# Gathering source rows once per group of edges into a ring, in a two-layer graph attention kernel

## The chip, the cores and the metric

The kernel runs on one core of a Trainium2 chip. The metric is the device time of one execution in microseconds. A core has five engines with queues of their own: TensorE (PE in the rows, with PEld for its weight loads), VectorE (DVE), ScalarE (ACT), GpSimd (POOL) and SyncE (SP), and 16 DMA engines that all queues share. A q behind an engine's name in a row (DVEq) means its sequencer: register, branch and semaphore instructions.

## What is computed

A graph has 6250 nodes with 128 features and 206,250 edges, sorted by destination, each with 64 attributes. Two graph attention layers follow each other, each with a layer norm and a relu ahead and a residual behind. Cut to what matters (`xl`, `xr` and `ee` are projections by weights):

```
# layer 0 ("gatv"), 4 heads of 32
msg = xl[src] + xr[dst] + ee              # one row for each edge
score = einsum('ehc,hc->eh', leaky_relu(msg, 0.2), att)
ex = exp(score - segment_max(score, dst)[dst])
out = segment_sum(ex / segment_sum(ex, dst)[dst] * xl[src], dst)
# layer 1 ("gat"), 8 heads of 16
e = leaky_relu(a_s[src] + a_d[dst], 0.2)
p = exp(e - segment_max(e, dst)[dst])
out = segment_sum(p / segment_sum(p, dst)[dst] * xw[src], dst)
```

In both layers the source row of every edge (`xl[src]`, or `xw[src]` with `a_s[src]`) is read from a table in HBM by index. That is the gather.

## The kernel before

**Groups, windows and steps.** The sorted edges are cut into 538 groups of 384 (`GS` = 3 tiles of 128). The nodes are cut into 49 windows of 128. A step is a pair of group and window that touch: 538 + 49 - 1 = 586 steps, padded to 590. A group that crosses from one window into the next is in two steps, so it is worked on twice with other edges masked. `step_tables` (line 116) finds the group and the window of each step on the device and makes tables by step: `t.groups`, `t.wins`, the source index `t.src_k`, the place of the destination in the window `t.rel_k`, and some for the running maximum.

**Batches.** Five steps (`NG`) are a batch of 15 tiles (`G`); 118 batches make a layer. Buffers of a batch exist three times (`RING`): `idx`, `place`, `rows`, `hot`, `val`, and `attrT` in gatv. `edges` (line 575) is written once for both layers (`lay.edge` is true for gatv). Each engine runs its own loop over batches (`run`, line 660: three batches written out, a hardware loop of three batches a turn, the rest written out), and semaphores tie the loops together.

**GpSimd** (`gather`, line 686) issues, for each batch, 15 indirect DMAs of 128 rows each into `rows[slot]`. Before the batch it waits for `staged`; before every third gather it waits on `val_made`, that the step which used these rows three batches ago has weighed them.

**SyncE** (`load`, line 701) loads the reset rows of a batch, in gatv also the edge attributes: it reads five group numbers into registers, waits for `msg_made` of the batch three before, issues five loads of `attrT`, waits for `agg_made`, and issues five loads into `val`.

**ScalarE** (`stage`, line 727) waits until the gathers of the slot's earlier batch have landed, then copies the batch's indices and places. Its other work makes the one-hot matrices of the steps (`off_nodes`, `one_hot`, `keep_turned`), the relu and the exponentials.

**TensorE** goes step by step (`batch`, line 901): the messages of a step two ahead, the transpose of a one-hot three ahead, the sums of a step two batches behind (`sums`), and at steps 1 to 3 of each batch a hand-over with DVE for the running maximum of the batch before: `turn_scores` and `turn_ends` in step 1, `turn_inits` in step 2, `turn_tops` in step 3.

**DVE** (`batch`, line 1119) works on three batches at once: `b` is scored, `c` is one behind, `cc` two behind. At the start of a batch it reads the windows of the coming accumulations into registers (`windows`, line 1084, six words). Then for each of five steps q, in this order: `add_rows` of the next step (gatv; messages plus gathered rows), `add_sums` of cc (the accumulation into `t.acc`, line 1082), a piece of the running maximum of c, `weigh`, another piece (`scan_tiles` at q = 0), `reduce`. At q = 4 of a batch gat has `scores_gat` (line 966), which adds the gathered scores. `weigh_rows` (line 1065) multiplies gathered rows by their probabilities: steps 0 to 2 of c at q = 3 and 4, steps 3 and 4 of cc at q = 0 and 1. It is the last reader of the rows and signals `val_made`. The wait for the gathers of a batch stands in `add_rows` at its first step (line 947) in gatv and in `scores_gat` (line 973) in gat:

```
dve.wait_ge(gathered[b.slot], (b.turn + 1) * G * 16)
```

## Time and profile before

| | us |
|---|---|
| median of 3 timed runs | 5159.47 |
| lowest and highest | 5157.5, 5164.57 |
| the profiled execution | 5166.9 |
| its span, first to last instruction | 5164.1 |

| busy in the span | us | share |
|---|---|---|
| PE | 3505.6 | 68% |
| POOL | 3472.1 | 67% |
| DVE | 3209.0 | 62% |
| PEld | 3055.6 | 59% |
| ACT | 2928.6 | 57% |

The shares are means over stages with different limits. Some 200 us of tables and projection stand at the start, then comes the edge loop of gatv up to about 2580 us, some 260 us of merging, graph norm and the second projection, the edge loop of gat from 2841 to about 5080 us, and a short end. The two loops are read each for itself. "Waited for" rows give an engine's idle time by what ended it; "issue" stands for time in which the engine waited for nothing that the profile shows, which can be its own sequencer at work.

### The profile page before, as it was taken

To read this page: it belongs to the slowest core of one execution; us is meant where nothing else is said; L and a number is where in the kernel's file an instruction comes from. 1 tells how busy PE (TensorE), PEld (TensorE's weight loads), DVE (VectorE), ACT (ScalarE), POOL (GpSimd) and SP (SyncE) were. 2 spreads that over 40 slices of the span, in tenths; PEclk is the share of its full clock that TensorE was granted. 3 is DMA by queue.
4 is the path that set the end of the run, shared out by engine and by line. 5 is a ranking of instruction groups with operands and counts; after the bars stand their busy time and mean duration, and the time that the engine had idled before them with its cause. 6 is when DMAs were issued, how large, how long until landed. Compare 5 with 4: busy or idle time off the path is not lost. (4 is left out here: it accounts for less than half of the span.)

```text
span 5164.1 us, 98644 instructions
## 1 busy us (share of the span) xinstructions
PE 3505.6 (68%) x22378; PEld 3055.6 (59%) x22379; DVE 3209.0 (62%) x9587; ACT 2928.6 (57%) x8557; POOL 3472.1 (67%) x3607
## 2 busy tenths in 40 slices
PE   1588888888888888888844566666665555555551
PEld 1377777777777777777732455555554444444441
DVE  3577777777777777777775445455555545455556
ACT  1366666666666666666512655555566555555560
POOL 1377777777777777777500777777777777777772
PEclk7799999999999999999856677777777777777775
DMA  3344444444444444444413222222222222222224
GB/s 73 87 99 100 104 101 105 102 102 98 106 98 104 99 106 98 105 99 104 74 45 87 60 59 59 59 59 59 59 59 59 59 59 59 59 59 59 59 59 87
DMA packets 464766, 411.42 MB, mean 80 GB/s; under 512 B 312033, under 2 KB 401988, under 8 KB 464728
## 3 DMA queue, kind: packets, MB, share of 16 engines
q0 software_dynamic: 118400, 261.43, 23.2%
q1 hardware_dynamic: 346328, 149.58, 11.3%
q8 instruction: 13, 0.21, 0.0%
q14 instruction: 25, 0.20, 0.0%
HBM read 394.58 MB, written 16.11 MB: 80 GB/s over the span
## 5 line engine op out<-in xcount | busy, mean ns | idle before, releaser
L694 POOL DMA_INDIRECT gatv_rows<-table,gatv_idx x1770 | 1750.5, 989 | 593.5 <-issue 505.9
L694 POOL DMA_INDIRECT gat_rows<-table,gat_idx x1770 | 1675.5, 947 | 539.7 <-issue 533.0
L893 PE MATMUL gatv_agg<-gatv_val,gatv_hot 128*128 128x201 f32 x3540 | 756.1, 352 | 234.5 <-DVE acc L1082 231.2
L851 PE MATMUL gatv_msg<-we,gatv_attrT 128*128 128x132 f32 x3540 | 795.6, 309 | 70.7 <-ACT gatv_hotT L769 47.7
L893 PEld LDWEIGHTS gatv_agg<-gatv_val,gatv_hot 128*128 128x128 f32 x3540 | 619.2, 201 | 257.4 <-issue 256.9
L853 PE MATMUL gatv_msg<-xr,gatv_hotT 128*128 x3540 | 739.4, 293 | 0.0
L893 PE MATMUL gat_agg<-gat_val,gat_hot 128*128 128x144 f32 x3540 | 700.6, 348 | 1.4 <-DVE acc L1082 1.4
L851 PEld LDWEIGHTS gatv_msg<-we,gatv_attrT 128*128 128x128 f32 x3540 | 590.5, 206 | 126.9 <-issue 48.9
L893 PEld LDWEIGHTS gat_agg<-gat_val,gat_hot 128*128 128x128 f32 x3540 | 634.9, 248 | 5.5 <-issue 2.0
L751 ACT ACTIVATE gat_hot<-iota,gat_place 128x128 f32<-128x128 f32 x1770 | 577.7, 390 | 68.6 <-PE gat_agg L893 57.1
L950 DVE TENSOR_TENSOR gatv_mes<-gatv_msg,gatv_rows 128x396 f32<-128x396 f32 x590 | 330.1, 559 | 433.8 <-DMA gatv_rows<-table,gatv_idx 391.6
L751 ACT ACTIVATE gatv_hot<-iota,gatv_place 128x128 f32<-128x128 f32 x1770 | 575.0, 388 | 30.9 <-DVE gatv_attrT L931 16.0
L853 PEld LDWEIGHTS gatv_msg<-xr,gatv_hotT 128*128 128x128 f32 x3540 | 588.3, 207 | 0.0
L774 ACT ACTIVATE gatv_mes<-gatv_mes 128x384 f32<-128x384 f32 x590 | 307.1, 520 | 450.1 <-DVE gatv_mes L950 447.3
L828 PE MATMUL gat_hotT_ps<-ident,gat_hot 128*128 128x128 f32 x1770 | 412.6, 356 | 60.7 <-ACT gat_hot L758 44.1
L1082 DVE TENSOR_TENSOR acc<-gat_agg,acc 128x144 f32 x590 | 179.9, 305 | 391.5 <-PE gat_agg L893 256.4
L863 PE MATMUL gat_mx<-ident,gat_score 128*120 128x128 f32 x118 | 51.9, 440 | 541.2 <-DVE gat_score L980 541.2
L975 DVE TENSOR_TENSOR gat_raw<-gat_raw,gat_rows 128x120 f32<-128x120 f32 x118 | 43.7, 370 | 587.1 <-DMA gat_rows<-table,gat_idx 586.9
L769 ACT ACTIVATE gatv_hotT<-gatv_hotT_ps 128x384 f32<-128x384 f32 x590 | 284.5, 482 | 204.9 <-PE gatv_hotT_ps L828 201.3
L758 ACT ACTIVATE gatv_hot<-gatv_hot,ones 128x384 f32<-128x384 f32 x590 | 358.0, 607 | 0.1
L758 ACT ACTIVATE gat_hot<-gat_hot,ones 128x384 f32<-128x384 f32 x590 | 357.7, 606 | 0.1
L732 ACT ACTIVATE gat_idx<-src_k 128x15 int32 (+1 forms) x119 | 25.5, 214 | 584.8 <-DMA gat_rows<-table,gat_idx 580.9
(292 smaller groups left out, 6206.9 us busy)
## 6 DMA issues: line engine op xcount, KB each, us to landing
gatv_attrT<-in_attrT SPq DMA_DIRECT2D x590, 96.0 KB
gatv_val<-in_attr SPq DMA_DIRECT2D x590, 96.0 KB
gatv_rows<-table,gatv_idx POOLq DMA_INDIRECT x1770
gat_rows<-table,gat_idx POOLq DMA_INDIRECT x1770
gat_res<-resets_r SPq DMA_DIRECT2D x118, 60.5 KB
gatv_res<-resets_r SPq DMA_DIRECT2D x118, 30.2 KB
table<-gatp_stage SPq DMA_DIRECT2D x7, 476.0 KB, 3.1
gatm_own<-table POOLq DMA_DIRECT2D x7, 476.0 KB, 4.4
```

Of the source, the lines that this page charges most:

```text
L694: pool.indirect_dma_start(rows[b.slot][:, j, :], None, lay.table, bass.IndirectOffsetOnAxis(idx[b.slot][:, j:j + 1], 0)).then_inc(gathered ...
L751: ins = act.activation(hot[b.slot][:, s, :], t.iota[:, :], ACT.Abs, bias=place[b.slot][:, s:s + 1])
L758: act.activation(part, part, ACT.Relu, scale=-1.0, bias=t.ones[:, 0:1]).then_inc(hot_made, 1)
L769: act.activation(hotT[step_slot(b, q)][:, :], hotT_ps[:, 0:GS * P], ACT.Copy).then_inc(hotT_made, 1)
L774: act.activation(part, part, ACT.Relu).then_inc(relu_made, 1)
L828: ins = pe.transpose(hotT_ps[:, j * P:(j + 1) * P], hot[b.slot][:, q * GS + j, :], t.ident[:, :])
L851: pe.matmul(out, attrT[b.slot][:, s * P:(s + 1) * P], t.we_full[:, :, :].rearrange("k h r -> k (h r)"), start=True, stop=False)
L853: ins = pe.matmul(out, turned_hot[:, j * P:(j + 1) * P], dst, start=False, stop=True)
L863: pe.transpose(mx[0:HG, 0:P], score[c.slot][:, :, :].rearrange("p h g -> p (h g)"), t.ident[:, :]).then_inc(turned, 1)
L893: ins = pe.matmul(agg[q % 2][:, 0:VW], hot[c.slot][:, s, :], val[c.slot][:, s, :], start=j == 0, stop=j == GS - 1)
L950: dve.tensor_tensor(mes[step_slot(b, q)][:, :, :].rearrange("p a r -> p (a r)"), msg[step_slot(b, q)][:, 0:GS * RW], rows[b.slot][:, q * G ...
L1082: dve.tensor_tensor(a, agg[q % 2][:, 0:VW], a, ALU.add).then_inc(added, 1)
```

## The change

The source rows of each group are gathered once, in the order of the groups, into a ring of 24 groups (`NR`), 4 groups (`CG`, 12 gathers) a load, 135 loads a layer (`LOADS`). The ring is one tile, `rows`. Indices come from `t.src`, loaded from the input as they are, so `t.src_k`, `srcr`, `srcf` and the index copies on ScalarE go. GpSimd's loop over the loads is written out. Before a load it waits until the steps that used the slot have weighed their rows (`t.frees`, read eight at a time into registers); after the fourth gather of a load it waits until the load before has landed, and says so by the semaphore `landed` (`confirm`).

A step finds its group's place in the ring in a table (`t.slots`, one for each layer since the rows have different widths) and the number of the load it needs in another (`t.lands`); both travel as three extra columns of `dst_rows` through `step_tables`. DVE reads them at the start of each batch into registers: five places for `weigh_rows`, five for `add_rows` or `scores_gat`, one load number, and uses the places as computed addresses. In gatv it waits for `landed` at the start of the batch, in gat in `scores_gat`, where the one addition of gathered scores for 15 tiles becomes five of 3 tiles.

In gatv, `attrT` changes from three buffers of a batch to five of a step: SyncE waits for `msg_made` of the same step one batch before ahead of each load, and the loads into `val` are issued one batch later than before, after the `attrT` loads of the next batch.

```diff
+CG = 4
+SLOTS = 6
+NR = SLOTS * CG
+LOADS = -(-GROUPS // CG)
...
-            for rows, table, done in ((dstr, io.dst_rows, rows_dst), (srcr, io.src_rows, rows_src)):
-                for c in range(KC):
-                    pool.indirect_dma_start(rows[:, c, :], None, table,
-                                            bass.IndirectOffsetOnAxis(group_i[:, c:c + 1], 0)).then_inc(done, 16)
+            for c in range(KC):
+                pool.indirect_dma_start(dstr[:, c, :], None, io.dst_rows,
+                                        bass.IndirectOffsetOnAxis(group_i[:, c:c + 1], 0)).then_inc(rows_dst, 16)
...
+            sp.dma_start(t.src[:, :], io.src).then_inc(tabs_in, 16)
...
+                sp.wait_ge(rows_dst, 16 * KC)
+                for i in range(3):
+                    sp.dma_start(io.tab_i[2 + i, :].rearrange("(c p) -> p c", p=P), dstr[:, :, GE + i]).then_inc(tabs_out, 16)
...
-            dve.wait_ge(rows_src, 16 * KC)
-            step(dve.tensor_copy(srcf[:, :, :], srcr[:, :, :]))
...
-        rows = [sb(f"rows{i}", [P, G, RW]) for i in range(RING)]
+        rows = sb("rows", [P, NR * GS * RW])
...
-            attrT = [sb(f"attrT{i}", [P, G * P]) for i in range(RING)]
+            attrT = [sb(f"attrT{i}", [P, GE]) for i in range(NG)]
...
-            def gather(b):
-                pool.wait_ge(staged, b.no + 1)
-                settle(pool)
-                for j in range(G):
-                    if b.reuses and j % GS == 0:
-
-                        pool.wait_ge(val_made, (b.no - RING) * NG + j // GS + 1)
-                        settle(pool)
-                    pool.indirect_dma_start(rows[b.slot][:, j, :], None, lay.table,
-                                            bass.IndirectOffsetOnAxis(idx[b.slot][:, j:j + 1], 0)).then_inc(gathered[b.slot], 16)
-
-            run(pool, gather)
+            def confirm(load):
+
+                slot, turn = load % SLOTS, load // SLOTS
+                pool.wait_ge(gathered[slot], (turn + 1) * 16 * GS * CG if load < LOADS - 1 else turn * 16 * GS * CG + 16 * GS * (GROUPS - load * CG))
+                pool.nop(nofuse=True).then_inc(landed, 1)
+
+            frees = []
+            for load in range(LOADS):
+                slot = load % SLOTS
+                if load >= SLOTS:
+
+                    if (load - SLOTS) % 8 == 0:
+                        n = min(8, LOADS - load)
+                        frees = nc.values_load_multi_w_load_instructions(
+                            t.frees[0:1, load - SLOTS:load - SLOTS + n], engines=(mybir.EngineType.Pool,), min_val=1,
+                            max_val=GROUPS + WINDOWS)[1]
+                    pool.wait_ge(val_made, frees[(load - SLOTS) % 8])
+                    settle(pool)
+                for k in range(load * CG * GS, min((load + 1) * CG, GROUPS) * GS):
+                    at = k % (NR * GS) * RW
+                    pool.indirect_dma_start(rows[:, at:at + RW], None, lay.table,
+                                            bass.IndirectOffsetOnAxis(t.src[:, k:k + 1], 0)).then_inc(gathered[slot], 16)
+                    if load and k == load * CG * GS + 3:
+                        confirm(load - 1)
+            confirm(LOADS - 1)
...
+                    c = behind(b, 1)
+                    if b.exists():
+                        groups = groups_of(b.no * NG)
+                        for q in range(NG):
+                            if b.some_before:
+                                sp.wait_ge(msg_made, (b.no - 1) * NG + q + 1)
+                                settle(sp)
+                            sp.dma_start(attrT[q][0:DE, :], io.attrT[:, bass.ds(groups[q] * GE, GE)]).then_inc(attrs_in[q], 16)
+                    if c:
+                        groups = groups_of(c.no * NG)
+                        if c.reuses:
+                            sp.wait_ge(agg_made, (c.no - RING + 1) * NG)
+                            settle(sp)
+                        for q in range(NG):
+                            sp.dma_start(val[c.slot][:, q * GS:(q + 1) * GS, ATTR:ATTR + DE],
+                                         io.attr[bass.ds(groups[q] * GE, GE), :].rearrange("(j p) d -> p j d", p=P)).then_inc(vals_in[c.slot], 16)
...
-                    act.wait_ge(gathered[b.slot], b.turn * G * 16)
                     act.wait_ge(hot_made, (b.no - RING + 1) * NG)
-                act.activation(idx[b.slot][:, :], t.src_k[:, bass.ds(b.no * G, G)], ACT.Copy)
...
-                if q == 0:
-                    dve.wait_ge(gathered[b.slot], (b.turn + 1) * G * 16)
...
-                                  rows[b.slot][:, q * GS:(q + 1) * GS, :].rearrange("p g r -> p (g r)"), ALU.add).then_inc(msg_added, 1)
+                                  rows[:, bass.ds(at, GS * RW)], ALU.add).then_inc(msg_added, 1)
...
-                dve.wait_ge(gathered[b.slot], (b.turn + 1) * G * 16)
+                dve.wait_ge(landed, land)
+                settle(dve)
                 dve.wait_ge(msg_added, b.no + 1)
-                dve.tensor_tensor(raw[:, :, :], raw[:, :, :], rows[b.slot][:, :, :].rearrange("p g (h r) -> p g h r", r=R)[:, :, :, C],
-                                  ALU.add).then_inc(joined, 1)
+                for q in range(NG):
+                    part = raw[:, q * GS:(q + 1) * GS, :]
+                    dve.tensor_tensor(part, part, rows[:, bass.ds(at[q], GS * RW)].rearrange("p (g h r) -> p g h r", h=H, r=R)[:, :, :, C],
+                                      ALU.add).then_inc(joined, 1)
...
+            def slots_of(step, n):
+                return nc.values_load_multi_w_load_instructions(
+                    t.slots[0 if edge else 1][0:1, bass.ds(step, n)], engines=(DVE,), min_val=0, max_val=(NR - 1) * GS * RW,
+                    skip_runtime_bounds_check_because="places in the ring")[1]
+
+            def landing(step):
+                return dve.value_load(t.lands[0:1, bass.ds(step, 1)], min_val=1, max_val=LOADS)
...
                 wins = windows(cc.no * NG, NG + bool(c)) if cc else windows(0, 1) if c else [0]
+                weighed = slots_of(cc.no * NG + 3, NG) if cc else [0, 0] + list(slots_of(0, 3)) if c else [0] * NG
+                if b.exists():
+                    new = slots_of(b.no * NG + edge, NG)
+                    land = landing(b.no * NG + NG - 1 + edge)
+                    if edge:
+                        dve.wait_ge(landed, land)
+                        settle(dve)
+                else:
+                    new = [0] * NG
```

## Rows read from the trace of the kernel before

**Rows 1.** Gathered rows in gat: count, duration ns min/median/max, first and last start us.
```profile
L694 POOL DMA_INDIRECT gat_rows<-table,gat_idx x1770: 941/947/1164, 2841.1 to 5055.0; - x197
...
L975 DVE TENSOR_TENSOR gat_raw<-gat_raw,gat_rows x118: 365/370/411, 2864.6 to 5064.5; 128x120 f32<-128x120 f32 x118
```

**Rows 2.** Timeline in gat: start us, duration us, instruction, idle before and what ended it.
```profile
4003.74 0.95 POOL L694 DMA_INDIRECT gat_rows<-table,gat_idx  x1 [0.30 <-issue]
...
4006.27 0.37 DVE L975 TENSOR_TENSOR gat_raw<-gat_raw,gat_rows 128x120 f32<-128x120 f32 x1 [5.50 <-DMA gat_rows<-table,gat_idx]
```

**Rows 3.** Waits in gat, 2900 to 5000 us: total us, times, longest us.
```profile
ACT gat_idx L732 <- DMA gat_rows<-table,gat_idx: 566.7, 111, 5.7
DVE gat_raw L975 <- DMA gat_rows<-table,gat_idx: 553.2, 111, 5.6
...
DVE acc L1082 <- PE gat_agg L893: 246.6, 217, 2.4
DVE acc L1082 <- issue: 125.7, 112, 1.6
...
POOL gat_rows L694 <- DVE gat_val L1071: 6.7, 22, 0.3
```

**Rows 4.** Gathered rows in gatv, as in rows 1.
```profile
L694 POOL DMA_INDIRECT gatv_rows<-table,gatv_idx x1770: 941/947/1627, 200.9 to 2543.3; - x197
L950 DVE TENSOR_TENSOR gatv_mes<-gatv_msg,gatv_rows x590: 548/554/573, 224.7 to 2567.1; 128x396 f32<-128x396 f32 x197
```

**Rows 5.** The page's costliest group: count, busy us, mean ns, idle before.
```profile
L694 POOL DMA_INDIRECT gatv_rows<-table,gatv_idx x1770 | 1750.5, 989 | 593.5 <-issue 505.9
```

**Rows 6.** Waits in gatv, 400 to 2400 us, as in rows 3.
```profile
DVE gatv_mes L950 <- DMA gatv_rows<-table,gatv_idx: 327.9, 99, 5.9
...
PE gatv_agg L893 <- DVE acc L1082: 192.9, 88, 4.6
...
DVE acc L1082 <- PE gatv_agg L893: 143.2, 164, 3.0
...
POOL gatv_rows L694 <- DVE gatv_val L1071: 78.7, 127, 1.9
...
DVE gatv_mes L950 <- issue: 20.8, 47, 0.7
```

**Rows 7.** Busy us by engine in a stretch of each loop, granted clock, DMA.
```profile
core 0: us, PE busy (x) PEld busy (x) DVE busy (x) ACT busy (x) POOL busy (x), PEclk, DMA share, GB/s
250.00:2490.00 2240.00, 1926.60 (x12925) 1738.17 (x12924) 1664.20 (x4946) 1469.63 (x4281) 1671.75 (x1692) 0.92 0.43 102
```

**Rows 8.** The loop line of all engines: GpSimd's branch, ns min/median/max.
```profile
L665 POOLq COMPARE_BRANCH  x76: 40/49/55, 310.5 to 5022.1; - x76
```

**Rows 9.** Register reads: DVE (mostly six words), PE (mostly five), SyncE (five).
```profile
L1085 DVEq TENSOR_LOAD <-step_rows x238: 321/1403/1432, 241.0 to 5074.8; - x119
L1085 DVEq FUSED_REGOPS  x152: 57/57/57, 300.0 to 5020.4; - x152
L1085 DVEq ALU_OP  x76: 40/40/45, 279.7 to 4983.3; - x76
...
L897 PEldq TENSOR_LOAD <-step_rows x238: 560/1233/1253, 216.3 to 5030.8; - x119
...
L707 SPq TENSOR_LOAD <-step_rows x118: 892/1448/1556, 200.5 to 2525.7; - x118
```

**Rows 10.** DVE's groups in gat, 2900 to 5000 us, as in rows 5.
```profile
L975 DVE TENSOR_TENSOR gat_raw<-gat_raw,gat_rows 128x120 f32<-128x120 f32 x111 | 41.1, 370 | 553.2 <-DMA gat_rows<-table,gat_idx 553.2
...
L1033 DVE COPY gat_fac_in<-gat_mx 128x8 f32<-128x8 f32 x112 | 17.5, 156 | 0.0
```

**Rows 11.** The gathers of the table stage and the cast behind them.
```profile
L258 DVE CAST srcf<-srcr x1: 1153/1153/1153, 44.2 to 44.2; 128x1920 f32<-128x1920 int32 x1
...
DMA to landing us min/median/max: 6.6/8.0/9.5
```

**Rows 12.** Waits at the attrT tile, all of gatv: total us, times.
```profile
DMA gatv_attrT<-in_attrT: 14.6, 13
```

More of the change, by code:

```diff
@@ L231, in _ @@
             step(dve.tensor_tensor(ends_at[:, :], ends_at[:, :], group_no[:, :], ALU.add))
+            step(dve.tensor_scalar(t.frees, ends_at[32:33, CG - 1:GROUPS:CG], 1.0, None, ALU.add), False)
             for c in range(KC):
@@ L284, in _ @@
         def _(pe):
-            for i in range(3 * KC):
+            for i in range(2 * KC):
                 what, c = divmod(i, KC)
                 if c == 0:
-                    pe.wait_ge(vec, (KEYED, KEYED, FLAGGED)[what])
+                    pe.wait_ge(vec, (KEYED, FLAGGED)[what])
                 if i >= 2:
@@ L634, in edges @@
         ENDS, INITS, GAPS = P, 3 * P, 3 * P + 8
-        gathered = [sem(f"gathered{i}") for i in range(RING)]
+        gathered = [sem(f"gathered{i}") for i in range(SLOTS)]
+        landed = sem("landed")
         resets_in = [sem(f"resets_in{i}") for i in range(RING)]
@@ L643, in edges @@
         if edge:
-            attrs_in = [sem(f"attrs_in{i}") for i in range(RING)]
+            attrs_in = [sem(f"attrs_in{i}") for i in range(NG)]
             vals_in = [sem(f"vals_in{i}") for i in range(RING)]
@@ L655, in edges @@
         val_made, agg_made, added = sem("val_made"), sem("agg_made"), sem("added")
-        PREPARED = 4 + (2 * RING if edge else 0)
+        PREPARED = 4 + (RING + NG if edge else 0)
         ATTR = RW + H
@@ L725, in _ @@
+            run(sp, load, 1)
         @block.scalar
@@ L929, in _ @@
             if edge:
-                for u in range(RING):
+                for u in range(NG):
                     dve.memset(attrT[u][DE:P, :], 0.0).then_inc(prepared, 1)
@@ L1131, in batch @@
                     if not edge and b.exists() and q == 4:
-                        scores_gat(b)
-                    after_reduce(c, cc, q)
+                        scores_gat(b, new, land)
+                    after_reduce(c, cc, q, weighed)
             if edge:
-                add_rows(FIRST, 0)
+                dve.wait_ge(landed, landing(0))
+                settle(dve)
+                add_rows(FIRST, 0, slots_of(0, 1)[0])
             run(dve, batch, 2)
```

105 lines of the change are left out of this document (48 added, 57 removed).

## The prediction

> **What bounds the kernel now.** I read the busy slices of the page first, then cut the time into its two edge loops, and asked in each what the engines wait for. In the loop of the second layer (gat) GpSimd alone sets the pace: its 1770 gathers start from 2841.1 to 5055.0 us [rows 1], which is 1.2515 us each, of which 0.95 is the instruction and 0.30 the step to the next [rows 2]. VectorE (DVE) runs 118 batches in that loop, 18.80 us each (2864.6 to 5064.5, 117 steps [rows 1]), and stands 553.2 us for gathers [rows 3]; over the 111.7 batches of that stretch of 2100 us that is 4.95 us a batch. So a batch without that wait takes DVE 13.85 us. GpSimd itself waits for DVE 6.7 us in all.
>
> In the first layer (gatv) GpSimd is nearly as full: its gathers start from 200.9 to 2543.3 [rows 4], 1.324 us each. Of this 0.989 is the mean instruction [rows 5] and 0.30 the step, so 1.29; the rest is waiting, of which 78.7 us in 2000 is for freed rows [rows 6]. The batch lasts 19.88 us (DVE's 590 additions start from 224.7 to 2567.1 [rows 4]). DVE waits 327.9 us for gathers, 3.26 a batch (100.6 batches in 2000 us), and 143.2 us for sums of TensorE (PE), 1.42 a batch [rows 6]. PE is busy 1926.6 of 2240 us and DVE 1664.2 [rows 7], 17.10 and 14.77 us a batch. In gatv there are therefore three engines close to each other: whatever GpSimd gives back, the next one takes over soon.
>
> **Fewer gathers.** The kernel before gathers 3 tiles for each of 590 steps, 1770 a layer; the new one 3 for each of 538 groups, 1614. That is 156 fewer. In gat they are worth 156 x 1.2515 = 195 us, GpSimd then needing 17.12 us a batch. In gatv GpSimd's own need is 1614 x 1.29 = 2082 us, 17.65 a batch, against 19.88 now: up to 263 us, if nothing else binds.
>
> **What GpSimd gets instead.** The Python loop over loads is unrolled: the branch goes, worth nothing, since it takes 49 ns [rows 8] and the mean spacing in gat, branches included, is that of the single gathers. The Trainium skill ("Runtime: NRT & Kernel Launch", Instruction fetch mechanics) says that a taken branch can force a fetch of code and that straight code avoids it; by that rule unrolling would gain a stall for each three batches. The trace differs: 1769 spacings of 1.2515 against the 0.95 + 0.30 of a single gather leave at most 3 us a layer for it, so the sum is the same by either. A wait for freed rows every 12 gathers takes the place of one every 3; those now cost nothing when met, the gather behind one has the same 0.30 us gap (the waits on rows of gat are 0.3 us at most [rows 3]). New is the confirm wait: after the fourth gather of a load GpSimd waits until all 12 of the load before have landed, with the next 8 gathers queued behind it, and DVE waiting for what it reports. In gat a batch's last gather starts at 4003.74 and DVE goes on at 4006.27 [rows 2], so a gather lands 2.5 us after its start; the confirm wait is reached with four gathers, 5 us, still to run. It is covered with 2.5 us to spare: I take 0, upper end 0.3 us for each of 135 loads (one step of 0.30), 40 us a layer, and no gain. Reading 8 release counts at a time, 17 times a layer, costs by the loads below about 1.9 us each: 0 if it lies beside the 8 gathers already queued, 32 us if not; I take 0.
>
> **What DVE gets: register loads.** This is the part that costs. A place in the ring is a number that DVE must read from a table: per batch five for weighing, five for adding (or scoring) and one load number. Today it reads the windows once a batch, six words, in 1.40 us at the median; one word took 0.32, the shortest [rows 9]. For five words PE shows 1.23 and SyncE 0.89 to 1.56 [rows 9]. I take 1.2, nearest to PE's, so 1.2 + 1.2 + 0.32 = 2.72 us, and 0.3 for the handling (some six register operations of 40 to 57 ns [rows 9], the wait on a register and the nop): 3.0 us a batch and layer, bounds 2.1 (0.89 twice and 0.32, no handling) and 4.0 (1.56 twice, 0.32, handling doubled). How much of the present 1.40 us shows? In gatv DVE idles 20.8 us before the first addition of a batch [rows 6], 0.2 a batch: 1.2 us are hidden behind instructions already queued. In gat it is 125.7 us before the first accumulation [rows 3], 1.1 a batch, 0.3 hidden. That cover is used up; so the new 3.0 us stand bare: DVE will stop 3.2 us at the start of a batch in gatv, 4.1 in gat. Behind them in DVE's queue is the whole batch, and PE and ScalarE (ACT) wait for that.
>
> The Trainium skill (same page and section) puts a register load at about 200 ns for each register. By that figure 11 words are an estimated 2.2 us in place of 2.72, and the forecast would be some 59 us lower in gatv; the trace has 234 ns a word for six, and I go by it.
>
> Smaller things on DVE: in gat one addition of 128x120, 0.37 us, becomes five of 128x24; the nearest rows are 0.16 (128x8) and 0.37 (128x120) [rows 10], I take 0.18 each, +0.5 us a batch (0.4 to 1.5). The computed places add a register step of 57 ns [rows 9] to ten instructions of a batch; it runs ahead beside instructions of 0.54 us, so 0.1, at most 0.9.
>
> **What these give.** In gat DVE's batch is 13.85 + 3.0 + 0.5 = 17.35 us if nothing of it is absorbed. But DVE also waits 246.6 us for sums of PE, 2.2 a batch [rows 3], and PE works on through the stop, so half of that goes: about 16.2, under GpSimd's 17.12. GpSimd stays the bound; I take off 195 less 8 for batches where the order turns, 187 (168 to 195).
> In gatv DVE has 14.77 busy + 3.2 stopped = 18.0, and I leave 0.4 of its other waits: 18.4. The gather wait of 3.26 us goes and a stop of nearly the same length comes, but in another place: now DVE stops with the accumulation of the last step behind it, and PE stands 192.9 us for that [rows 6]; after the change the stop lies between batches, where PE has nearly two steps of messages and sums that need nothing of DVE (the first that does is `turn_ends`, which waits for `scan_tiles`, at the end of the second step). So I count PE's wait and most of DVE's wait for PE as gone. (19.88 - 18.4) x 118 = 175 us. PE's need of 17.10 is at a granted clock of 0.92 [rows 7], a mix of 1.2 and 2.4 GHz, and it can only fall if PE stands less.
>
> **The rest, near nothing.** The step tables lose five gathers and one cast of 1.15 us (L258 [rows 11]) and gain three short stores and three short row loads: -1 us (within 5). The 0.8 MB index load is issued at the start, beside 80 us of table work. The edge attributes: attrT goes from three batches of buffers to five steps, and SyncE now waits step by step. PE waits 14.6 us for them in all now [rows 12]; a buffer is refilled right after its use and needed a batch later, so I see the distance grow rather than shrink: 0, within 15 us. SyncE reads its group numbers twice a batch, 1.45 us more by its own row [rows 9], with a whole batch to do it in. ACT no longer waits for gathers (566.7 us in gat [rows 3]) nor copies indices, 0.2 us a batch; not on the path.
>
> Sum on the profiled execution, 5166.9 us (span 5164.1): -187 - 175 - 1 = 4804. The three timed runs have a median of 5159.5, 7.4 lower, so 4796.
>
> **Rivals.**
> A. *The register loads replace the gather wait in gatv.* Nothing is absorbed: 19.88 - 3.26 - 0.2 + 3.2 + 0.1 = 19.7 us a batch, a gain of 21; gat 17.35, a gain of 171: 4967. For it: stop and old wait are of one size at one place. Against: 1.42 us of PE waits that have to go. Values between A and the forecast count here.
> B. *GpSimd's floor in both layers*, DVE's stop being hidden wholly: 263 + 195: 4701. For it: the deeper ring, 24 groups. Against: 14.77 + 3.2 is over 17.65 already.
> C. *Slower: the loads cost more and nothing absorbs them.* A's gain of 192 us is gone when they take 0.8 us a batch more than my 3.0 (192 / 236 batches of both layers), 3.8 us. At the upper bound of 4.0 it is 5159.5 - 192 + 236 = 5203. Against: it needs both ends at once.
> D. *The change doesn't do what it says: gathers saved come back as confirm waits.* That decides when landing takes more than the 6.3 us of five spacings. Gathers in the table stage landed after 8.0 us [rows 11]; then 1.7 us x 270 loads = 460 us on top of the forecast, 5256. Against: 2.5 us in the loop.
>
> **Chances.** Forecast 0.62 (own range 4740 to 4870), A 0.20, B 0.12, C 0.04, D 0.02. The range from 4705 to 4960 holds the forecast, most of A and B, and the bounds of the loads. Beyond 0.2% (10 us, about what a measurement can tell from no change): faster 0.94, same 0.01, slower 0.05.
>
> **What will show it.** Right: 1614 gathers a layer still 1.25 us apart in gat, about 17.2 us a batch there, DVE still waiting about 1 us a batch for landings before its small additions; in gatv some 3 us of idle on DVE at each batch start marked as issue and no longer as gathers, with 18.4 us a batch, and GpSimd waiting for freed rows. Wrong: register loads much over or under 3 us more, a gap on GpSimd before each fifth gather of a load, or PE waiting for attrT.

## The result, and the profile after

The changed kernel takes 4927.18 us (median of 4 runs, 4926.79 to 4932.46) against 5161.48 (4 runs, 5157.50 to 5164.57): a ratio of 0.9549, 95% interval 0.9532 to 0.9565, so 234 us less. The forecast was 4796 with a range of 4705 to 4960: the sign and the range held. The gain was 363 us on paper and is 239 in the profiled executions (spans 5164.1 and 4925.1).

Where the gain lies is read from first and last starts. First the rows of the changed kernel that answer to [rows 1, 4], with DVE's accumulations behind them, and below them the accumulations of the kernel before (count, duration ns min/median/max, first and last start us).

```profile
L713 POOL DMA_INDIRECT gatv_rows<-table,src x1614: 938/944/1652, 201.3 to 2435.4; - x180
L713 POOL DMA_INDIRECT gat_rows<-table,src x1614: 940/944/1387, 2771.1 to 4796.4; - x180
...
L972 DVE TENSOR_TENSOR gatv_mes<-gatv_msg,gatv_rows x590: 548/555/572, 221.4 to 2499.4; 128x396 f32<-128x396 f32 x197
...
L1000 DVE TENSOR_TENSOR gat_raw<-gat_raw,gat_rows x590: 183/199/268, 2802.7 to 4824.1; 128x24 f32<-128x24 f32 x197
...
L1107 DVE TENSOR_TENSOR acc<-gat_agg,acc x590: 287/308/310, 2823.1 to 4841.8; 128x144 f32 x197
```

```profile
L1082 DVE TENSOR_TENSOR acc<-gat_agg,acc x590: 287/308/310, 2885.8 to 5080.9; 128x144 f32 x197
```

In gat the gathers went from 2213.9 us to 2025.3, 188.6 less (forecast 187), 17.17 us a batch (13.68 gathers), 1.2556 us apart. In gatv the 590 additions went from 2342.4 us to 2278.0, 64.4 less (forecast 175): 19.34 us a batch (589 steps of five to a batch, 117.8) in place of the 18.4 of the sum. The tail grew: from the last gather to the end it was 109.1 us and is 128.7, 19.6 more, because GpSimd now ends further ahead of DVE. What lies ahead of and between the loops lost 3.3 and 2.3 us. So of the 124 us that the sum had too much, 111 are gatv and 20 the tail.

The waits of the changed kernel in gatv (400 to 2400 us, 103.4 batches) and in gat (2900 to 5000 us), which answer to [rows 6] and [rows 3]:

```profile
DVE gatv_mes L972 <- issue: 344.6, 97, 4.3
...
PE gatv_mx L892 <- DVE gatv_bwd L1014: 270.0, 104, 3.5
...
POOL gatv_rows L713 <- DVE gatv_val L1096: 174.3, 71, 5.4
...
DVE acc L1107 <- PE gatv_agg L917: 72.5, 191, 1.4
...
DVE gatv_mes L972 <- POOLq L697: 16.7, 5, 3.8
```

```profile
DVE acc L1107 <- issue: 475.1, 112, 5.1
...
PE gat_mx L892 <- DVE gat_bwd L1014: 382.2, 112, 4.8
...
DVE acc L1107 <- PE gat_agg L917: 172.3, 215, 1.7
...
DVE gat_raw L1000 <- POOLq L697: 18.1, 8, 5.7
...
POOL gat_rows L713 <- DVE gat_val L1096: 4.9, 16, 0.3
POOL gat_rows L713 <- DMA gat_rows<-table,src: 2.4, 8, 0.3
```

The gather waits of DVE (327.9 and 553.2 us before) are gone in gatv, and 18.1 us of them are left in gat. In their place DVE stands at "issue", once a batch: 344.6 + 16.7 us in gatv, 3.49 us a batch (five of these stops are put down to GpSimd's sequencer, POOLq, but are no longer than the others). PE stands behind it: it waits 270.0 us, 2.6 a batch, for DVE's scans. GpSimd, relieved, waits 174.3 us for freed rows in gatv, but next to nothing in gat. Its group over all of gatv (count, busy us, mean ns, idle before by what ended it):

```profile
L713 POOL DMA_INDIRECT gatv_rows<-table,src x1614 | 1584.7, 982 | 650.6 <-issue 472.2 <-DVE gatv_val L1096 176.5 <-DMA gatv_rows<-table,src 1.8
```

DVE's busy time in gatv is as before, 1672.41 of 2180 us, 14.83 a batch:

```profile
core 0: us, PE busy (x) PEld busy (x) DVE busy (x) ACT busy (x) POOL busy (x), PEclk, DMA share, GB/s
250.00:2430.00 2180.00, 1870.08 (x12962) 1723.78 (x12963) 1672.41 (x4964) 1434.63 (x4182) 1542.59 (x1571) 0.94 0.43 101
```

One such stop as the timeline shows it, DVE first, then PE (start us, duration us, instruction, idle before and what ended it):

```profile
1018.41 0.54 DVE L1096 TENSOR_TENSOR gatv_val<-gatv_rows,gatv_prob 128x384 f32<-128x384 f32 x1
1022.74 0.57 DVE L972 TENSOR_TENSOR gatv_mes<-gatv_msg,gatv_rows 128x396 f32<-128x396 f32 x1 [3.79 <-issue]
...
1024.30 0.39 DVE L1014 TENSOR_TENSOR_SCAN gatv_bwd<-gatv_res,gatv_mx 60x128 f32<-60x128 f32 x1
```

```profile
1020.68 1.19 PE L917 MATMUL gatv_agg<-gatv_val,gatv_hot 128*128 128x201 f32 x6
1024.84 0.21 PE L892 MATMUL gatv_mx<-ident,gatv_fwd 60*1 60x60 f32 x1 [2.96 <-DVE gatv_bwd L1014]
```

DVE has nothing from 1018.95 to 1022.74, while its sequencer reads the table. PE works on for some 3 us and then stands until the scan behind the stop is done.

What that does to DVE's own waits for PE's sums is seen when the batches of the timeline are taken one by one. The profile has the clock that TensorE was granted, and it has two levels, 1.2 and 2.4 GHz (0.50 and 1.00 in the rows). The batch above (1022.74 to 1037.59) ran at the upper level throughout. In the next one the clock fell at 1043.89, half a microsecond after PE had begun again behind its stand:

```profile
1022.74:1037.59 14.85, 12.47 (x92) 11.39 (x93) 14.68 (x44) 11.89 (x36) 11.50 (x12) 1.00 0.45 106
1043.89:1047.30 3.41, 3.41 (x16) 3.41 (x17) 3.34 (x15) 1.67 (x5) 2.67 (x3) 0.50 0.26 60
1047.30:1056.00 8.70, 8.70 (x67) 8.12 (x65) 7.38 (x21) 6.97 (x22) 5.67 (x7) 1.00 0.54 129
```

The same pair of products takes 0.39 us at the upper level and 0.64 at the lower, and DVE then waits for sums in this batch; in the batch before it waited for none:

```profile
1038.23 0.39 PE L877 MATMUL gatv_msg<-xr,gatv_hotT 128*128 x2
1044.32 0.64 PE L877 MATMUL gatv_msg<-xr,gatv_hotT 128*128 x2
```

```profile
1048.57 0.37 DVE L1107 TENSOR_TENSOR acc<-gatv_agg,acc 128x201 f32 x1 [0.37 <-PE gatv_agg L917]
1052.09 0.37 DVE L1107 TENSOR_TENSOR acc<-gatv_agg,acc 128x201 f32 x1 [0.37 <-PE gatv_agg L917]
```

All batches of the stretch (400 to 2400 us, to 2150 in the last kernel; the last two kernels are experiments below), parted by whether the clock fell in them (over 0.2 us at the lower level); means in us, a batch taken from first scan to first scan:

| kernel, batches | a batch | clock at the lower level | DVE's stop or gather wait | DVE's wait for PE's sums |
|---|---|---|---|---|
| before, with a fall: 99 of 100 | 19.89 | 3.15 | 3.50 | 1.43 |
| changed, no fall: 37 | 18.49 | 0 | 3.67 | 0 |
| changed, with a fall: 66 | 19.75 | 3.46 | 3.43 | 1.13 |
| changed, second read, no fall: 7 | 19.80 | 0.05 | 5.02 | 0 |
| changed, second read, with a fall: 88 | 20.99 | 4.14 | 4.55 | 1.25 |
| changed, read under the scans, no fall: 74 | 17.56 | 0 | 2.62 | 0 |
| changed, read under the scans, with a fall: 22 | 19.62 | 3.88 | 3.38 | 1.00 |

In the changed kernel 66 of 67 falls came within 1.8 us after PE had begun again behind that stand, and the other one during it. So the waits for sums that the change leaves in gatv lie in the batches with a fall, and in no others. (In the kernel before with fewer gathers, an experiment below, DVE waits some 0.7 us for sums in batches without a fall too: its stop stands in another place, and the clock is not all there.)

The reads themselves (sequencer of DVE: windows, two times five places, landing number; count, ns min/median/max):

```profile
L1110 DVEq TENSOR_LOAD <-step_rows x238: 309/1411/1443, 243.4 to 4836.1; - x119
...
L1115 DVEq TENSOR_LOAD <-step_rows x475: 321/1182/1203, 217.8 to 4837.3; - x159
...
L1120 DVEq TENSOR_LOAD <-step_rows x237: 305/310/574, 213.0 to 4812.5; - x119
```

The medians are those of the forecast (1.2, 1.2 and 0.32 us new, 1.40 old).

### The profile page after: what moved, and what is told of

Read it like the earlier page. It is cut to its first block and busy times, and to the rows that moved or that the text cites. A ratio compares the mean times of both kernels' runs of the same rounds, so it can differ in the third digit from the quotient of the medians.

```text
span 4925.1 us, 101791 instructions
## 1 busy us (share of the span) xinstructions
PE 3542.2 (72%) x22363; PEld 3152.4 (64%) x22364; DVE 3244.8 (66%) x10061; ACT 2840.4 (58%) x8314; POOL 3160.7 (64%) x3290
## 5 line engine op out<-in xcount | busy, mean ns | idle before, releaser
L713 POOL DMA_INDIRECT gatv_rows<-table,src x1614 | 1584.7, 982 | 650.6 <-issue 472.2
L713 POOL DMA_INDIRECT gat_rows<-table,src x1614 | 1534.6, 951 | 491.7 <-issue 484.1
L875 PE MATMUL gatv_msg<-we,gatv_attrT 128*128 128x132 f32 x3540 | 764.5, 299 | 25.1 <-ACT gatv_hotT L794 14.2
L917 PE MATMUL gat_agg<-gat_val,gat_hot 128*128 128x144 f32 x3540 | 759.2, 369 | 1.2 <-DVE acc L1107 1.2
L917 PEld LDWEIGHTS gat_agg<-gat_val,gat_hot 128*128 128x128 f32 x3540 | 692.2, 268 | 5.2 <-issue 1.8
L875 PEld LDWEIGHTS gatv_msg<-we,gatv_attrT 128*128 128x128 f32 x3540 | 563.2, 198 | 78.9 <-ACT gatv_hotT L794 41.0
L853 PE MATMUL gat_hotT_ps<-ident,gat_hot 128*128 128x128 f32 x1770 | 443.6, 378 | 58.8 <-ACT gat_hot L783 41.3
L794 ACT ACTIVATE gat_hotT<-gat_hotT_ps 128x384 bf16<-128x384 f32 x590 | 281.4, 477 | 180.5 <-PE gat_hotT_ps L853 179.1
L1096 DVE TENSOR_TENSOR gat_val<-gat_rows,gat_prob 128x384 f32<-128x384 f32 x590 | 319.0, 541 | 34.1 <-ACT gat_prob L805 33.8
L853 PE MATMUL gatv_hotT_ps<-ident,gatv_hot 128*128 128x128 f32 x1770 | 317.1, 292 | 21.5 <-ACT gatv_hot L783 21.5
```

The costliest lines, as they stand in the source:

```text
L713: pool.indirect_dma_start(rows[:, at:at + RW], None, lay.table, bass.IndirectOffsetOnAxis(t.src[:, k:k + 1], 0)).then_inc(gathered[slot], 16)
L794: act.activation(hotT[step_slot(b, q)][:, :], hotT_ps[:, 0:GS * P], ACT.Copy).then_inc(hotT_made, 1)
L853: ins = pe.transpose(hotT_ps[:, j * P:(j + 1) * P], hot[b.slot][:, q * GS + j, :], t.ident[:, :])
L875: pe.matmul(out, attrT[q][:, j * P:(j + 1) * P], t.we_full[:, :, :].rearrange("k h r -> k (h r)"), start=True, stop=False)
L917: ins = pe.matmul(agg[q % 2][:, 0:VW], hot[c.slot][:, s, :], val[c.slot][:, s, :], start=j == 0, stop=j == GS - 1)
L1096: dve.tensor_tensor(val[c.slot][:, part, 0:RW].rearrange("p g (h r) -> p g h r", r=R)[:, :, :, 0:C], rows[:, bass.ds(at, GS * RW)].rearran ...
```

## The experiments

The theory after this profile: DVE's stop for the reads is what gatv pays, more than once over, and the rest of the change did what it should. The rivals: gatv's rest belongs to GpSimd's gathers and their free rows, to the confirm wait, or to the new way of fetching the edge attributes. All runs are given with the 590 additions of gatv and the 590 accumulations of gat, each from its first start to its last, so that one layer can be told from the other; a batch is that span over 117.8. Each ratio is to the kernel before in the same series of runs, and its median there went from 5147.7 to 5165.4 us, so a difference between medians of two series is good to some 15 us.

| kernel | median us | ratio to before, 95% | gatv us (a batch) | gat us (a batch) |
|---|---|---|---|---|
| before | 5161.5 | | 2342.4 (19.88) | 2195.1 (18.63) |
| changed | 4927.2 | 0.9532 to 0.9565 | 2278.0 (19.34) | 2018.7 (17.14) |
| attributes alone | 5165.6 | 0.9996 to 1.0015 | 2339.5 (19.86) | 2194.5 (18.63) |
| before, 14 of 15 gathers | 4904.1 | 0.9483 to 0.9514 | 2232.0 (18.95) | 2041.8 (17.33) |
| before, 13 of 15 gathers | 4590.2 | 0.8873 to 0.8902 | 2076.6 (17.63) | 1894.0 (16.08) |
| changed, 11 of 12 gathers | 4890.1 | 0.9481 to 0.9513 | 2275.9 (19.32) | 1993.3 (16.92) |
| changed, a read without use | 4926.5 | 0.9555 to 0.9587 | 2279.5 (19.35) | 2016.6 (17.12) |
| changed, second read | 5245.6 | 1.0145 to 1.0179 | 2457.0 (20.86) | 2152.9 (18.28) |
| changed, read under the scans | 4785.3 | 0.9256 to 0.9286 | 2136.9 (18.14) | 2014.3 (17.10) |
| changed, aligned table | 4793.3 | 0.9298 to 0.9329 | 2153.3 (18.28) | 2014.0 (17.10) |
| aligned, 11 of 12 gathers | 4462.7 | 0.8634 to 0.8663 | 1985.7 (16.86) | 1848.8 (15.69) |
| changed, early confirm | 5034.9 | 0.9766 to 0.9799 | 2283.9 (19.39) | 2117.4 (17.97) |

**The edge attributes alone, in the kernel before.** attrT in five buffers by step, fetched a batch ahead; everything else as before.

```diff
-                    if q == 0:
-                        pe.wait_ge(attrs_in[b.slot], (b.turn + 1) * NG * 16)
+                    pe.wait_ge(attrs_in[q], (b.no + 1) * 16)
```

> The kernel before with one part of the change alone: the transposed edge attributes are kept by step (five buffers) and fetched step by step, one batch ahead in the queue of SyncE, as the changed kernel does; gathers, ring and reads of VectorE are as before. Theory: nothing, as the wait for them was 14.6 us in 13 places before; the whole 0 within 15 us. Rival (the five smaller fetches in SyncE's queue, with their register read, come late or push other fetches back): more than 30 us slower, in gatv alone.

5165.6 us against 5162.7 in the same series, ratio 1.0005: this part is worth nothing, either way.

**Fewer gathers alone, in the kernel before.** No table, no ring, no reads.

```diff
-                for j in range(G):
+                for j in range(14):
```

> The kernel before with 14 of the 15 gathers of each batch (it leaves out the source rows of one tile in 15; those rows stay zero), without a table, a ring or a read more. The changed kernel issues 13.68 gathers a batch, so this lies between. Theory (both layers of before go at GpSimd's rate: its gathers came every 1.324 us in gatv, the spacing of the kernel with the aligned table, where GpSimd never stood idle, and every 1.252 us in gat): gatv -140 to -160 us, gat -140 to -150, in all 4850 to 4885. Rival (in gatv VectorE and TensorE wait for each other at little less than 19.7 us a batch, so the fewer gathers are not to be had there without moving work): gatv -0 to -60, in all 4950 to 5015.

> The kernel before with 13 of the 15 gathers of each batch (two tiles in 15 left out), nothing else. Theory (GpSimd's rate down to VectorE's own chain, which was 16.6 us a batch in gatv and 15.7 in gat with the aligned table and 11 of 12 gathers): gatv -260 to -312 us, gat -280 to -300, in all 4550 to 4625. Rival (VectorE's chain without any new stop is the 18.4 us a batch of the forecast): gatv -150 to -190, gat -280 to -300, in all 4670 to 4735.

gat followed the number of gathers: 153 and 301 us less. gatv gave 110 for the first gather, between its theory (140 to 160) and its rival (0 to 60): GpSimd still waited for freed rows, 109.2 us in all of gatv against 87.5 before. The second gave 155 more, 266 in all, which is the theory of that run: at 17.63 us a batch it went below the 18.4 of the forecast, so without the reads no chain of DVE's or PE's stands at 18.4. Between the two, at the changed kernel's 13.68 gathers a batch, lies a gain of some 160 us in gatv (110 + 0.32 x 155); the changed kernel has 64. (The ring is another there, so this is a comparison, not a share.) DVE still waits for gathers with 14 (400 to 2300 us):

```profile
DVE gatv_mes L952 <- DMA gatv_rows<-table,gatv_idx: 241.3, 95, 5.3
```

**Fewer gathers in the changed kernel.**

```diff
-                    pool.indirect_dma_start(...)
+                    if k % (CG * GS) != CG * GS - 1:
+                        pool.indirect_dma_start(...)
```

> The changed kernel without the last of the 12 gathers of each load (it leaves out the source rows of one tile in 12; those rows stay zero), nothing else changed. GpSimd's work falls by a twelfth, 1.43 us a batch. Theory (VectorE's own chain binds gatv, and in gat stands just behind GpSimd: it waited for gathers 18 us there): gatv 0 to -15 us, gat -10 to -40, in all 4870 to 4917. Rival (GpSimd binds either layer by more than that): gat -120 to -165, and gatv, whose gathers waited 174 us for freed rows, -30 or more; in all under 4800.

4890.1 us. gatv moved by 2 us, gat by 25: GpSimd had a twelfth of its work taken away, and in gatv only its waiting for freed rows grew. That waiting, over both loops (us, times):

```profile
  DVE gatv_val L1100: 359.9, 91
  DVE gat_val L1100: 123.6, 62
```

In the changed kernel these were 176.5 and 5.2 us. So GpSimd doesn't bind gatv after the change, and in gat DVE's own batch is only 0.2 us shorter than GpSimd's, where the sum had 0.9 (16.2 against 17.12).

**One more read, unused, and then used.** The first try added a read whose values nothing used.

```diff
+                    slots_of(b.no * NG + edge, NG)
```

> The changed kernel with one more read of five places a batch on VectorE, whose values nothing uses. By the reads in the changed kernel's trace one costs 0.6 us in one batch of four and 1.2 in the others, 1.0 to 1.1 a batch, with its handling 1.1 to 1.2. Theory (VectorE's stop is paid in full): gatv +120 to +140 us; gat +100 to +130, since VectorE there has 18 us of waiting for gathers in the whole loop to give; in all 5150 to 5195. Rival one (gat is GpSimd's, and its slack takes the read): gat +0 to +30, in all 5050 to 5100. Rival two (gatv's own waits take it as well): under 5000.

4926.5 us, which answers nothing: the trace has 475 reads of that line as without it, so the read was left out when the kernel was built. The second try used every other value.

```diff
+                    again = slots_of(b.no * NG + edge, NG)
+                    new = [again[q] if q % 2 else new[q] for q in range(NG)]
```

> The changed kernel with the five places to add read twice in each batch, the odd ones used from the second read (in the kernel with one more read whose values nothing used, the read was left out when it was built: 475 reads of that line in both traces). All of the computation is done. The added read costs 1.0 to 1.2 us a batch by the reads in the trace of the changed kernel. Theory (VectorE's stop is paid in full in gatv; in gat VectorE stands 0.2 us a batch behind GpSimd, as the run with 11 of 12 gathers showed, where gat fell by 25 us): gatv +115 to +140 us, gat +90 to +130; in all 5130 to 5195. Rival one (gat has slack): gatv +115 to +140, gat 0 to +30, in all 5040 to 5100. Rival two (slack in both): under 5000.

5245.6 us: 318 more than the changed kernel, and 1.4 to 1.8% slower than the kernel before. The size was above all that was expected. In gatv a batch grew by 1.52 us. Its waits, 400 to 2400 us (95.9 batches):

```profile
DVE gatv_mes L972 <- issue: 424.2, 92, 5.5
...
PE gatv_mx L892 <- DVE gatv_bwd L1014: 354.5, 95, 4.7
...
DVE acc L1107 <- PE gatv_agg L917: 108.0, 227, 1.4
...
DVE gatv_mes L972 <- POOLq L697: 16.5, 4, 5.0
```

The stop grew from 3.49 to 4.60 us a batch, 1.10 more; DVE's wait for PE's sums grew from 0.70 to 1.13, 0.43 more; together 1.53. PE stood 3.7 us a batch for the scans in place of 2.6. The longer stand alone didn't make DVE wait: in the seven batches in which TensorE's clock stayed up, with stops of 5.0 us on the mean, DVE waited for no sum. The clock now fell in 88 of 95 batches, in place of 66 of 103, and there DVE waited 1.25 us. So a microsecond of stop costs 1.4 here, the clock's part with it; no run changed the clock alone. In gat the batch grew by 1.14 us: GpSimd's lead of 0.2 was all the slack there was.

**The same reads, one of them elsewhere.** The read of the places to weigh stands behind the scans of the first step instead of between the two others.

```diff
-                weighed = slots_of(cc.no * NG + 3, NG) if cc else ...
+                weighed = [0] * NG
...
                     before_reduce(c, q, wins[-1], weighed)
+                    if q == 0:
+                        weighed = slots_of(cc.no * NG + 3, NG) if cc else ...
```

> The changed kernel with one of its reads, that of the five places to weigh, moved from the start of a batch to behind the scans of its first step, where it stands behind some 1.0 us of VectorE's own queued work instead of behind two other reads. As many reads, of the same words. Theory (what is paid is not the reads but their standing in a row: VectorE's queue covers about 1.2 us of a stop, once): the moved read hides for the most part, gatv -70 to -130 us, gat -10 to -30 (GpSimd is next there); in all 4770 to 4850. Rival one (a read stops VectorE wherever it stands): gatv 0 within 20, gat 0 within 10; in all 4895 to 4945. Rival two (it delays the scans' successors, so TensorE and ScalarE wait longer): slower, above 4950.

4785.3 us: 142 less than the changed kernel, with 475 reads of that line as there (median 1.186 us). gatv fell by 141, a little more than expected, gat by 4, less than the 10 to 30. The stop in the timeline is now 2.50 us (the row names PE's product as what ended it; the remaining reads, 1.43, 1.19 and 0.31 us, stand in DVE's sequencer from 1024.76 to 1027.94), and behind it DVE works through the moved read, 1.20 us from 1029.14, without a gap:

```profile
1028.60 0.57 DVE L972 TENSOR_TENSOR gatv_mes<-gatv_msg,gatv_rows 128x396 f32<-128x396 f32 x1 [2.50 <-PE gatv_msg L877]
1029.08 0.36 DVE L1107 TENSOR_TENSOR acc<-gatv_agg,acc 128x201 f32 x1
1029.36 0.56 DVE L979 TENSOR_TENSOR gatv_mes<-gatv_mes,att 128x396 f32<-128x396 f32 x1
1029.83 0.41 DVE L1012 TENSOR_TENSOR_SCAN gatv_fwd<-gatv_res,gatv_mx 60x128 f32<-60x128 f32 x1
```

TensorE's clock fell in 22 of 96 batches, and in the other 74 DVE waited for no sum. GpSimd now is the bound of both loops. Its group over all of gatv shows 13 us of waits that are not its own step:

```profile
L713 POOL DMA_INDIRECT gatv_rows<-table,src x1614 | 1625.1, 1007 | 491.8 <-issue 478.4 <-DVE gatv_val L1096 7.3 <-DMA gatv_rows<-table,src 6.1
```

**Shorter reads.** One table by batch, 16 words from a multiple of 16, read as 8 and 8 and one landing number. The core of the edit, shortened:

```diff
-                wins = windows(cc.no * NG, NG + bool(c)) if cc else ...
-                weighed = slots_of(cc.no * NG + 3, NG) if cc else ...
...
-                    new = slots_of(b.no * NG + edge, NG)
+                    one, two = packed(b.no, 0, 8, WINDOWS - 1), packed(b.no, 8, 8)
+                    wins, weighed, new = one[0:6], one[6:8] + two[0:3], two[3:8]
...
-    ring = np.stack([at % NR * GS * RWS[0], at % NR * GS * RWS[1], at // CG + 1], 1)
+    ring = np.stack([at % NR, at % NR, at // CG + 1], 1)
```

> The changed kernel with its table read in another way: the windows, the places to weigh and the places to add of one batch stand in 16 words that begin at a multiple of 16, and VectorE reads them as 8 and 8 words and one landing number, in place of six, five, five and one that may begin anywhere. Places are kept as a group's number in the ring and scaled in the address. All of the computation is done. In the trace of the changed kernel GpSimd's 8 words at a multiple of 8 took 0.58 us in 23 of 34 reads, VectorE's six 1.41 us and five 1.18 us at the median, 0.83 and 0.59 in the batches whose place is a multiple of 4. Theory (the second term of the sum was too small because VectorE's stop for the reads and what gathers around it is paid in full in gatv): the stop falls from about 3.6 us a batch (mean of the four alignments) to about 1.5, gatv from 19.34 us a batch to between 17.7 (its gathers by themselves) and 18.1, so 145 to 195 us less there; gat, where GpSimd is never idle, 0 to 10 us less; in all 4725 to 4785 us. Rival (gatv's rest is GpSimd waiting for freed rows, or TensorE, and the stop is only where it shows): gatv above 18.9 a batch, 50 us less at most, in all above 4870.

4793.3 us. The reads and DVE's issue stops (400 to 2400 us, 109.4 batches) and GpSimd's group:

```profile
L1125 DVEq TENSOR_LOAD <-step_rows x477: 556/596/1198, 214.0 to 4702.7; - x159
```

```profile
DVE gatv_mes L982 <- POOLq L704: 226.0, 17, 15.0
...
DVE gatv_mes L982 <- issue: 116.4, 91, 1.5
...
DVE acc L1117 <- PE gatv_agg L927: 24.3, 52, 1.1
```

```profile
L720 POOL DMA_INDIRECT gatv_rows<-table,src x1614 | 1645.7, 1020 | 491.8 <-issue 475.3 <-DMA gatv_rows<-table,src 12.2 <-DVE gatv_val L1106 4.3
```

A read of 8 words takes 0.60 us, the stop (the issue row) fell to 1.1 us a batch, DVE's wait for PE's sums from 0.70 to 0.22. The POOLq row is something else here: 17 waits of 13 us on the mean, in which DVE, now ahead, waits for gathers to be reported. gatv fell by 125, short of the 145 to 195 expected, and the whole is 8 us above the expected range: GpSimd hardly stands there any more (16.5 us) and yet needs 18.1 us a batch (its gathers from 197.5 to 2333.8 us, 1.324 apart), not the 17.7 that the text took from the sum. The mean gather is 1.020 us here, against 0.982 in the changed kernel. gat fell by 5, as expected.

**Both: shorter reads and fewer gathers.** The edit of the run with 11 of 12 gathers, made in the kernel with the aligned table.

> The kernel with the aligned table, without the last of the 12 gathers of each load (it leaves out the source rows of one tile in 12). With the aligned table GpSimd's gathers ran without a gap in both layers: 1.324 us each in gatv, 1.258 in gat. Theory (both layers now are GpSimd's, and VectorE's chain stands well behind): gatv falls to 11/12 of its 2136 us or to VectorE's own 16.9 to 17.2 us a batch, whichever is more, so -105 to -165 us; gat falls to VectorE's chain, which was 16.9 a batch before 2.1 us of stop went, so it goes down by the whole twelfth, -130 to -165; in all 4465 to 4560. Rival (VectorE or TensorE is close behind GpSimd here as well, the gain of the aligned table was all there is): each layer -10 to -50, in all 4690 to 4770.

4462.7 us: both layers fell as if GpSimd were alone, by 168 and 165 us, at or just over the top of what the theory allowed, where the same edit took 2 and 25 in the changed kernel. That settles what held the changed kernel: with a stop of 1.1 us in place of 3.5 DVE's chain is under 16.9 us a batch in gatv and under 15.7 in gat. The group of the gathers shows GpSimd still without waits:

```profile
L724 POOL DMA_INDIRECT gatv_rows<-table,src x1480 | 1517.8, 1026 | 450.9 <-issue 436.1 <-DVE gatv_val L1110 9.5 <-DMA gatv_rows<-table,src 5.2
```

**The confirm wait, uncovered.**

```diff
-                    if load and k == load * CG * GS + 3:
+                    if load and k == load * CG * GS:
```

> The changed kernel with the wait that confirms a load moved from behind the 4th gather of the next load to behind the 1st: its cover falls from four gathers, 5.0 us, to one, 1.26 us, with a median landing of 2.5 us after the issue begins. Theory (the wait costs nothing as it is because four gathers cover it, and a landing is about 2.5 us): now GpSimd stands 0.2 to 0.6 us a load in gat, 135 loads, +25 to +80 us there; in gatv, where GpSimd has 174 us of other waits, 0 to +30. In all 4950 to 5035. Rival one (landings vary so much that four gathers do not cover the worst either, and waits are already in the 4927): more than +150. Rival two (a landing is confirmed within one gather): 0 within 10.

5034.9 us, 108 more, of it 99 in gat (expected 25 to 80) and 6 in gatv. GpSimd in gat, timeline:

```profile
4015.63 0.94 POOL L713 DMA_INDIRECT gat_rows<-table,src  x1 [0.30 <-issue]
4016.88 0.94 POOL L713 DMA_INDIRECT gat_rows<-table,src  x1 [0.30 <-issue]
4018.97 0.94 POOL L713 DMA_INDIRECT gat_rows<-table,src  x1 [1.16 <-DMA gat_rows<-table,src]
```

The last gather of a load starts at 4015.63, and GpSimd goes on 3.34 us later, 0.30 of it the step. So for GpSimd's wait a landing is 3.0 us here, not the 2.5 at which DVE went on in [rows 2]. As the change has it, the next gather would start five spacings, 6.28 us, after the last one of a load in any case, so 3.34 us are covered with 2.9 to spare: all waits put down to landings are 4.2 us (2.4 in gat, 1.8 in gatv). The mechanism holds; the price of an uncovered wait was 0.73 us a load in gat, where 0.2 to 0.6 was expected.

## Why the prediction was right, and where it was not

**The number.** By the prediction's own words values between A and the forecast count for A, which had 0.20 of the chances, and the forecast's own range ended at 4870. So 4927 lies in the stated range because that range took in most of A as well. What was foreseen is the way, gat and the price of the reads; what was not is gatv.

**GpSimd in gat: right.** 156 gathers fewer gave 188.6 us of its span, forecast 187, and it is the bound. The margin was not: DVE's batch is 0.2 us shorter than GpSimd's, not 0.9, so DVE hardly waits for landings there (18.1 us in the whole loop, where a microsecond a batch was to be seen). Its stop was told well (475.1 us of issue, 4.2 a batch over the 113.3 batches up to 4841.8; forecast 4.1). But its wait for PE's sums fell from 2.2 to 1.5 us, not by half, and the one for PE's maxima (`gat_init`) rose from 0.4 to 0.9 (101.8 us, 44.0 before), which the sum didn't have. That the layer ends with DVE, not with GpSimd's last gather, I left out: the deeper ring lets GpSimd end earlier, and 19.6 us of the gain came back in the tail.

**The price of the reads: right.** 1.18 twice and 0.31 were forecast as 2.72. The stop of 3.2 us a batch in gatv was 3.5. The five small additions take 0.199 us each, against 0.18.

**What the stop does to the rest of gatv: the step that failed.** The sum was 14.77 busy + 3.2 stopped + 0.4 of other waits. Measured: 14.83 + 3.49 + 0.70 for PE's sums + 0.3 of gaps too short to be listed = 19.3. The step was to count PE's wait and most of DVE's as gone, because PE has nearly two steps of work during the stop, until `turn_ends`. PE does wait at `turn_ends` and nowhere else, as told; but in the timeline above its work lasts 2.9 us from the beginning of the stop, while the stop is 3.8 and DVE needs 1.9 more up to the end of the scan. So it stands, 2.6 us a batch on the mean. Where TensorE's clock stayed up all the same, in 37 of 103 batches, DVE waited for no sum and a batch took 18.49 us: there the forecast's 18.4 held, with a longer stop (3.67) in the place of the other waits. In the other 66 the clock fell to 1.2 GHz behind the stand, DVE waited 1.13 us for sums, and a batch took 19.75. The prediction had PE's need at one mean clock, 0.92, and no term for a fall behind the new stand. Of the 0.94 us a batch that were missing 0.6 are waits and 0.3 is the stop. The second read showed the same ratio, 1.10 of stop and 0.43 of wait, and the two kernels with a shorter stop have 18.14 and 18.28, under the forecast, held by GpSimd.

**Rivals.** A (nothing absorbed, 4967) was nearest in gatv: 19.7 against 19.34; the truth, 4927, lies between it and the forecast. C did not come, since the reads cost what was forecast, but the second read, 1.03 us more by its own rows, shows what it would have meant: the kernel was slower than before, and 318 us in 236 batches, 1.35 a batch, were paid. At that rate the change's 234 us are gone with 0.76 us of reading more. The text had 0.8 and is near by luck: it took a gain of 192 us, paid for once. B's floor was not reached by any run: with GpSimd next to never idle in gatv the gathers came every 1.312 and 1.324 us, not 1.29, so 17.9 to 18.1 us a batch is what it did there. D had its mechanism and not its size: a landing takes 3.0 us and is covered.

**The parts at nothing.** The attributes: 0, shown alone. The unrolled loop, the release counts and the confirm wait together: 1.2556 us a gather in gat against 1.2515, 7 us a layer at most. The spacing did not fall when the branch went, so it had cost nothing to be seen, as the row had it. The Trainium skill ("Runtime: NRT & Kernel Launch", Instruction fetch mechanics) has a stall only for a taken branch whose target is outside the code that the engine holds; whether this one's was, no run here shows.

**A version that beats both** came out of this: the changed kernel with one read moved under the scans, 4785.3 us, 0.9271 of before (0.9256 to 0.9286) and 142 us less than the change. It is held by GpSimd in both layers, as the kernel with the aligned table is (0.9314 of before), so moving and shortening reads together should win little more; that was not tried.

## What to carry to other kernels

When a change swaps a wait for a stop of the same engine, do not count the other engine's waits as gone because it has work meanwhile: set its work in the shadow against the stop plus all that follows up to the instruction it waits for. If that engine is TensorE, look at its granted clock behind the new stand, batch by batch: a mean over the loop hides that some batches pay and others don't. Reads of registers cost by where they stand: three in a row are paid, one behind an engine's queued work is not, and a table laid out in aligned blocks shortens them. And when the bounding engine is relieved, look who is how far behind it before its gain is booked, down to who ends the loop.

## What the runs showed of the hardware that was not expected

A register read's time depends on where the words begin: five words take 1.18 us at the median and 0.59 in the batches whose place is a multiple of 4, and eight words from a multiple of 8 take 0.60. The forecast went by 234 ns a word; in eight aligned words it is 75. The Trainium skill ("Runtime: NRT & Kernel Launch", Instruction fetch mechanics) has about 200 ns for each register. The unaligned reads, some 235 ns a word, come near that; the aligned ones do not. That the words of an aligned read come four at a time would fit these rows (one word 0.31 us, six aligned ones 0.83), but is only argued.

In gatv a gather was longer in the kernels in which GpSimd hardly waited: 0.982 us on the mean in the changed kernel, 1.007, 1.020 and 1.026 in the three where its waits were under 17 us. In gat, with less DMA traffic, it was 0.95 throughout, waiting or not. What does that in gatv was not tried.

TensorE's granted clock can fall in some turns of a loop and not in others: in gatv of the changed kernel it fell in 66 of 103 batches, behind or, once, during its stand at `turn_ends`, and those batches took 19.75 us against 18.49.
